# Reordered steps of two attention stages, and slab halves subtracted in pieces

**Profile.** The page is one execution under the profiler, slowest core; times in us unless marked ns, Lnnn a source line. Parts: engine busy times, 40 slices in busy tenths (PEclk is TensorE's granted clock), DMA queues, the critical chain, the costliest instruction groups (busy, mean ns, idle before and its releaser), DMA issues.

```text
span 799.0 us, 28678 instructions
## 1 busy us (share of the span) xinstructions
PE 695.8 (87%) x10377; PEld 594.7 (74%) x10378; DVE 549.6 (69%) x1706; ACT 411.1 (51%) x986; POOL 352.5 (44%) x367
## 2 busy tenths in 40 slices
PE   7899989997766899779999898855799999999992
PEld 4788877786665888357787777632699999999991
DVE  4466787998684666737888999874366656666561
ACT  2566666766434666226666555542354454544540
POOL 1255565776652222337777656455032323323222
PEclk8999999999899999989999999976999999999997
DMA  4344244342335465414444334113323223232221
GB/s 159 117 137 140 79 128 127 118 126 93 107 129 164 157 190 179 132 41 155 153 150 151 91 111 138 42 48 120 115 49 54 42 45 53 46 53 41 44 28 20
DMA packets 53258, 81.33 MB, mean 102 GB/s; under 512 B 7728, under 2 KB 42672, under 8 KB 52912
## 3 DMA queue, kind: packets, MB, share of 16 engines
q1 hardware_dynamic: 40448, 55.50, 23.2%
q0 software_dynamic: 12144, 24.06, 12.2%
q10 hardware_dynamic: 576, 0.53, 0.2%
HBM read 51.79 MB, written 28.28 MB: 100 GB/s over the span
## 4 chain that ended last, share of the span: by engine, by line
PE 48%; DVE 24%; DMA 8%; issue 8%; POOL 7%; ACT 2%; SPq 1%; ACTq 0%; DVEq 0%; POOLq 0%
PE bank L1751 16%; PE bank L1776 13%; DVE bank L1001 5%; DVE work L1024 3%; PE bank L1738 3%; DMA work<-in_slab 3%; POOL rstd L598 2%; PE bank L1496 2%; POOL arena L606 2%; PE bank L1459 2%; DMA work<-xg 2%; PE bank L1558 2%; PE bank L1470 2%; PE bank L1518 1%; POOL work L625 1%
## 5 line engine op out<-in xcount | busy, mean ns | idle before, releaser
L1751 PE MATMUL bank<-work,arena 128*128 128x128 bf16 x2436 | 194.6, 221 | 0.0
L1776 PE MATMUL bank<-arena,work 128*128 x1077 | 174.2, 273 | 2.0 <-DVE work L1414 1.2
L1751 PEld LDWEIGHTS bank<-work,arena 128*128 x2436 | 163.6, 99 | 6.0
L664 POOL DMA_INDIRECT out_x<-work,x x39 | 61.3, 1571 | 169.4 <-DVE work L1360 153.4
L1001 DVE TENSOR_REDUCE bank<-bank 128x4 f32<-128x512 f32 x128 | 83.0, 694 | 37.5 <-PE bank L1483 20.0
L949 ACT ACTIVATE work<-bank,b 128x128 f32<-128x128 f32 x156 | 44.6, 369 | 108.1 <-PE bank L1751 108.1
L1776 PEld LDWEIGHTS bank<-arena,work 128*128 128x128 bf16 x1077 | 90.5, 98 | 7.8 <-issue 2.6
L598 POOL TENSOR_TENSOR rstd<-vareps,mhalf 128x1 f32<-128x1 f32 x64 | 38.6, 603 | 107.7 <-DVE vareps L982 107.4
L648 POOL DMA_INDIRECT xg<-work,slot_pair x64 | 63.4, 991 | 45.5 <-issue 20.7
L606 POOL TENSOR_TENSOR arena<-work,arena 128x384 bf16<-128x384 f32 (+1 forms) x52 | 71.1, 1390 | 27.0 <-PE bank L1483 25.6
L804 ACT ACTIVATE work<-bank 128x512 f32<-128x512 f32 x128 | 66.1, 602 | 19.2 <-PE bank L1528 19.2
(11 more groups left out here) (177 smaller groups left out, 1502.1 us busy)
## 6 DMA issues: line engine op xcount, KB each, us to landing
work<-in_slab SPq DMA_DIRECT2D x32, 512.0 KB, 4.5
work<-in_slab SPq DMA_DIRECT2D x32, 192.0 KB, 2.7
work<-xg SPq DMA_DIRECT2D x48, 128.0 KB, 2.0
y<-work POOLq DMA_DIRECT2D x24, 256.0 KB, 2.6
work<-xg SPq DMA_DIRECT2D x40, 130.0 KB, 2.2
work<-in_ctxT SPq DMA_DIRECT2D x32, 128.0 KB
xg<-blank SPq DMA_DIRECT2D x32, 128.0 KB, 2.7
x<-in_x SPq DMA_DIRECT2D x16, 128.0 KB, 2.5
```

The costliest lines, as they stand in the source:

```text
L664: pool.indirect_dma_start(out, bass.IndirectOffsetOnAxis(ap=whom[:, j:j + 1], axis=0), yrow[j % 4 // 2][:, j % 2, :], None, compute_op=ALU ...
L1751: i = pe.matmul(to, column(w, c, e, most, P), v, start=(k == 0 and q == 0), stop=(k == KT - 1 and q == 2))
L1776: i = pe.matmul(bank[6 + j.par][:, 0:D], a, column(w, c, e, most, D), start=(k == 0 and q == 0), stop=(k == nk - 1 and q == 2))
```

**Starting point.**

| | before |
|---|---|
| time, median of 3 runs | 801.79 us (794.36 to 801.79) |
| profiled execution | 800.72 us, span 799.0 us, granted TensorE clock 0.95 |
| TensorE matmul busy | 695.8 us (87%) |
| VectorE busy | 549.6 us (69%) |
| ScalarE busy | 411.1 us (51%) |
| GpSimd busy | 352.5 us (44%) |
| DMA | 81.33 MB, mean 102 GB/s |
| chain that ended last, by engine | PE 48%, DVE 24%, DMA 8%, issue 8%, POOL 7%, ACT 2% |

**Task.**

```python
x = x + jnp.tanh(g_xattn[0]) * _L0_xattn_ref(_layernorm(x), ctx_1024, ctx_1024, ...)   # 16 heads, causal
x = x + jnp.tanh(g_ffn[0]) * _L0_ffn_ref(_layernorm(x), ...)     # 16 experts, top 2, hidden 128, and a shared expert
x = x + jnp.tanh(g_xattn[1]) * _L1_xattn_ref(_layernorm(x), ctx_1024, ctx_1024, ..., mask_BxS_ik0)
x = x + jnp.tanh(g_ffn[1]) * _L1_ffn_ref(_layernorm(x), ...)     # 8 experts, top 2, hidden 1024

# inside an attention
logits = jnp.einsum('bqhd,bkhd->bhqk', qh, kh) * scale
attn = jax.nn.softmax(logits, axis=-1)
out = jnp.einsum('bhqk,bkhd->bqhd', attn, vh).reshape(B, Tq, D)
return out @ Wo + bo

# inside an expert stage
logits = jnp.einsum('bsd,de->bse', x, router_w) + router_b
topk_scores, topk_idx = jax.lax.top_k(logits, TOP_K)
```

**Modification.** Five things are done at once. On GpSimd, a step begins with the subtractions, then come the scatters, which wait for the value product of the tile before (`pe_pv`), then in layer 1 the gather (fetch), then the powers, and then the low part of the rows, which is now made one step ahead of its scatter (`rows_made`, `rows_sent`). On TensorE, ranking and routing stand in front of the turned maxima instead of at the end of the step. On VectorE, logits and the rank's reading stand between the score maxima and the division, and the parts of the choice move to other steps. The halves ahead of layer 0 go to two places, two in each of the steps 0 to 4 and one each in steps 7 and 8, instead of one in each of twelve steps. The subtraction of a staged half is cut into pieces of at most 512 columns: two pieces for a half of 1024 columns in layer 1, one piece for a half of 384 in layer 0; the halves ahead are not cut.

```diff
@@ -156,7 +156,9 @@
     return slice(half * SLAB[L] // 2, (half + 1) * SLAB[L] // 2)
 
 
-AHEAD = {step: (10 + k // 2, k % 2, k) for k, step in enumerate((0, 1, 2, 3, 4, 8, 9, 10, 11, 12, 13, 14))}
+AHEAD = {}
+for k in range(12):
+    AHEAD.setdefault(k // 2 if k < 10 else k - 3, []).append((10 + k // 2, k % 2, k % 2 if k < 10 else 0, k // 2 if k < 11 else 6))
 ALONE = {9: (9, 0, T + 8), 11: (9, 1, T + 8), 13: (7, 0, T + 9), 15: (7, 1, T + 9)}
 
 
@@ -180,16 +182,21 @@
     return isinstance(t.v, int) and t.v in steps
 
 
-LATE = 13
-ROWS_LAST = {16: (9, 10), 17: (11, 12), 18: (13, 14, 15)}
-
-
-def rows_at(t):
-
-
-    if t.v in ROWS_LAST:
-        return [Tile(0, k) for k in ROWS_LAST[t.v]]
-    return [t.plus(-7)] if inside(t, -7) else []
+LATE = 14
+MADE_LAST = {16: (10, 11), 17: (12, 13), 18: (14, 15)}
+SENT_LAST = {16: (9, 10), 17: (11, 12), 18: (13, 14, 15)}
+
+
+def rows_made(t):
+
+
+    return [Tile(0, k) for k in MADE_LAST[t.v]] if t.v in MADE_LAST else [t.plus(-6)] if t.v >= 6 else []
+
+
+def rows_sent(t):
+
+
+    return [Tile(0, k) for k in SENT_LAST[t.v]] if t.v in SENT_LAST else [t.plus(-7)] if t.v >= 7 else []
 
 
 def pair_of(q):
...
@@ -466,13 +477,14 @@
                     c = slab_half(L, half)
                     need(sp, lo_ok[half], n)
                     if L:
-                        sp.wait_ge(ahead_lo, len(AHEAD))
+                        for place, done in enumerate(ahead_lo):
+                            sp.wait_ge(done, 7 - 2 * place)
                     sp.dma_start(stage[:, c], A[f"slab{L}"][tile][:, c]).then_inc(stage_in[half], 16)
 
             def load_ahead_stage(step):
-                tile, half, k = AHEAD[step]
-                need(sp, ahead_lo, k)
-                sp.dma_start(stage[:, slab_half(1, 1)], A["slab1"][tile][:, slab_half(1, half)]).then_inc(ahead_in, 16)
+                for tile, half, place, k in AHEAD[step]:
+                    need(sp, ahead_lo[place], k)
+                    sp.dma_start(aside[place], A["slab1"][tile][:, slab_half(1, half)]).then_inc(ahead_in[place], 16)
 
             def load_wat(L, n):
                 i = "qkvo".index(n)
...
+                        piece = slice(first, min(first + 512, c.stop))
+                        i = pool.tensor_tensor(wlo[L][:, tile, piece], stage[:, piece], whi[L][:, tile, piece], ALU.subtract)
+                    i.then_inc(lo_ok[half], 1)
 
             def split_ahead(step):
-                tile, half, k = AHEAD[step]
-                c = slab_half(1, half)
-                pool.wait_ge(ahead_hi, k + 1)
-                pool.tensor_tensor(wlo[1][:, tile, c], stage[:, slab_half(1, 1)], whi[1][:, tile, c], ALU.subtract).then_inc(ahead_lo, 1)
+                for tile, half, place, k in AHEAD[step]:
+                    c = slab_half(1, half)
+                    pool.wait_ge(ahead_hi[place], k + 1)
+                    pool.tensor_tensor(wlo[1][:, tile, c], aside[place], whi[1][:, tile, c], ALU.subtract).then_inc(ahead_lo[place], 1)
 
             def split_shared(half):
                 c = slice(half * NS // 2, (half + 1) * NS // 2)
@@ -682,7 +697,7 @@
                     fetch(Tile(0, 2))
 
                 def attend(t, L=L):
-                    rows = rows_at(t)
+                    made, sent = rows_made(t), rows_sent(t)
                     if inside(t, -1) and t.v < T:
                         pool.wait_ge(pe_s, 4 * (T * L + t.v) + 1)
                         split_lo(L, t.v - 1)
@@ -690,17 +705,21 @@
                             split_ahead(t.v - 1)
                         if L == 0 and t.v in (6, 7):
                             split_shared(t.v - 6)
+                    if t.v < T:
+                        need(pool, pe_pv, T * L + t.v if t.v else 0)
+                        for k in sent:
+                            scatter(L, k)
+                    if L and inside(t, 3):
+                        fetch(t.plus(3))
                     if inside(t, 2):
                         power(0, t.plus(T * L + 2))
                     if inside(t, -2) and t.v < T:
                         power(1, t.plus(T * L - 2))
                     if t.v == T:
                         power(1, t.plus(T * L - 1))
-                    for k in rows[:1]:
-                        if not (L and k.v >= LATE):
+                    if t.v < T:
+                        for k in made:
                             low_rows(L, k)
-                    if L and inside(t, 3):
-                        fetch(t.plus(3))
                     if t.v == T - 1:
                         power(1, t.plus(T * L - 1))
                         split_lo(L, t.v)
@@ -708,13 +727,16 @@
                         for k in {T: (13, 14), T + 1: (15,)}.get(t.v, (t.v - 3,)):
                             if 0 <= k < T:
                                 low_turned(Tile(0, k))
-                    for i, k in enumerate(rows):
-                        if i and not (L and k.v >= LATE):
-                            low_rows(L, k)
-                        scatter(L, k)
-                        if L == 0 and t.v == T + 2:
-                            for q in LEFT[i] + (LEFT[i + 1] if i == 2 else []):
-                                shared_low(q)
+                    if t.v >= T:
+                        for i, k in enumerate(sent):
+                            if k.v >= made[0].v and not (L and k.v >= LATE):
+                                low_rows(L, k)
+                            scatter(L, k)
+                            if L == 0 and t.v == T + 2:
+                                for q in LEFT[i] + (LEFT[i + 1] if i == 2 else []):
+                                    shared_low(q)
+                        if sent[-1].v < made[-1].v and not (L and made[-1].v >= LATE):
+                            low_rows(L, made[-1])
                 tiles(pool, T + LAG, T + LAG, 0, attend, gate)
                 if L == 0:
                     tiles(pool, SLOT_TILES[0] // 2, 2, 2, store_y)
...
 
             def split_ahead(step):
-                tile, half, k = AHEAD[step]
-                act.wait_ge(ahead_in, 16 * (k + 1))
-                act.activation(whi[1][:, tile, slab_half(1, half)], stage[:, slab_half(1, 1)], ACT.Copy).then_inc(ahead_hi, 1)
+                for tile, half, place, k in AHEAD[step]:
+                    act.wait_ge(ahead_in[place], 16 * (k + 1))
+                    act.activation(whi[1][:, tile, slab_half(1, half)], aside[place], ACT.Copy).then_inc(ahead_hi[place], 1)
 
             act.wait_ge(gate_in, 16)
             act.activation(tgate[:], gates[:], ACT.Tanh).then_inc(set_ok, 1)
...
                     if t.v == T:
                         xnT_copy(1, L, t.plus(-2))
-                    if L and t.v >= 7 and (t.v % 2 or t.v >= T):
-                        fade({T: 10, T + 1: 12, T + 2: 14}.get(t.v, t.v - 7))
-                    last = 0 if t.v < T else len(rows) if L else 1
-                    for k in rows[:last]:
-                        high_rows(L, k)
+                    if L and t.v >= 6 and (t.v % 2 == 0 or t.v >= T):
+                        fade({T: 10, T + 1: 12, T + 2: 14}.get(t.v, t.v - 6))
+                    if L and t.v >= T:
+                        for k in rows:
+                            high_rows(L, k)
                     if L == 0 and t.v >= T:
+                        high_rows(L, rows[0])
                         shared(pair_of(2 * (t.v - T) + 2))
-                        for k in rows[1:2]:
-                            high_rows(L, k)
+                        if rows[1].v < T - 1:
+                            high_rows(L, rows[1])
                     if inside(t, -1) and t.v < T:
                         inverse_sums(L, t.plus(-1))
                     if L == 0 and inside(t, 1):
...
@@ -1192,6 +1218,10 @@
 
                     if inside(t, 0):
                         scores(L, t)
+                    if t.v <= T and inside(t, -3):
+                        logits(L, t.plus(-3))
+                    if t.v % 2 == 0 and 6 <= t.v <= T:
+                        last(t.v - 6, 2)
                     if L and inside(t, 1):
                         queries(t.plus(1))
                     if inside(t, -1) and t.v < T:
@@ -1204,40 +1234,32 @@
                         moments(1, L, t.plus(-2), (x_ok, t.v + T * L - 1))
                     if inside(t, 2):
                         normalise(0, L, t.plus(2))
-                    if inside(t, -1) and t.v < T - 1:
+                    if inside(t, -1):
                         residual(L, t.plus(-1))
                     if inside(t, -2) and t.v < T:
                         normalise(1, L, t.plus(-2))
-                    if inside(t, -1) and t.v >= T - 1:
-                        residual(L, t.plus(-1))
                     if step_is(t, T - 1, T):
                         moments(1, L, t.plus(-1), (x_ok, t.v + T * L))
                     if L == 0 and t.v == T:
                         shared(pair_of(0))
-                    if t.v < T:
```

(68 more changed lines are left out.)

**Predicted.** It took a loop through TensorE, VectorE, GpSimd and ScalarE, one turn per token-tile step, to bound both attention stages, not one busy engine. Sum: 801.8 - 12 - 7 - 8 + 12 + 21 = 808 us, range 788 to 828.

**Outcome.** The kernel now needs 6.4% more time.

The changed kernel takes 847.69 us (median of 10 runs, 844.28 to 852.5) against 795.33 us (791.08 to 801.79) for the kernel before on the same chip: a ratio of 1.0644, with a 95% interval of 1.0605 to 1.0683. By the ratio it is slower by 51 us (the two medians lie 52 us apart), and it is beyond the range of 788 to 828 us.

What follows compares the result with a forecast made beforehand.

Steps and rivals of the forecast that it cites:

- gains of 27 us: Savings claimed in the attention stages: 12 us and 7 us in layer 0, 8 us in layer 1.
- The gather's delay: Layer 1: gather in front of the power makes it about 1.9 us later in 13 loop steps, counted as 21 us lost.
- Two halves ahead per step: Layer 0, steps 0 to 4: one more subtraction before the second load, about 2.3 us longer per step, 12 us lost.
- The division freed: Late layer 0: GpSimd's subtraction no longer holds up VectorE's last division, 1.8 us off some seven steps, 12 us gained.
- Routing off the end of the step: Some 30 steps: 0.5 us off each, half lost because VectorE takes logits before the division, 7 us gained.
- 8 us in layer 1 from shorter holds and earlier gathers: Layer 1: shorter holds and gathers that come in time, 8 us gained.
- The chances: Whole kernel: 0.27 for faster by over 1%, 0.31 for within 1%, 0.42 for slower by over 1%.
- The faster way out: Gather's delay and second load hide under existing loop waits, all three gains stay: about 780 us; faster by over 1%: 0.27.

**Why the time rose by 51 us where 6 us were forecast.**

The main cause is the gather of layer 1, which GpSimd now issues between VectorE's combination and its own power. Put back behind the powers, and nothing else undone, the kernel takes 811.6 us instead of 847.7; put in front of the powers alone, in the kernel before, it makes 841.2 us of 797.4. Two steps of the prediction failed: it put nothing for TensorE's clock, which cost some 22 us, and it counted gains of 27 us, of which in sum none came. (The forecast started from 801.8 us, the median of three runs; over ten runs the kernel before takes 795.3 us.)

- **The gather's delay: right in mechanism, too small by half.** The prediction saw that the gather can begin only when the combination of the step is done, so that the power comes 1.9 us later on the loop of 13 steps, and priced that at 21 us. In one step that was read, the power comes 2.2 us later. Measured with TensorE's clock held up, the delay costs 20 us over layer 1's steps. What the prediction did not price is the clock: TensorE now waits 2.1 to 3.0 us for the normalised tile in 12 of the steps (34.6 us in all, 4.4 us before), its granted clock in layer 1's steps falls from 0.99 to 0.85, and the 16 score matmuls behind the wait take 2.02 us instead of 1.08, at 1.2 instead of 2.4 GHz. Filling the wait with 40 small matmuls on zeros brought the clock back to 1.00 and the kernel from 847.7 to 827.3 us, with the delay still there. So the term of 21 us was about 43 us, half delay and half clock. The Trainium skill, page "TensorE: Matmul & The Clock Gate", "Part 1: The HAM clock gate", says that the clock is set by how busy TensorE has been recently; the trace agrees, with 0.85 granted beside the waits and 1.00 when they were filled.
- **Two halves ahead per step: right.** 12 us were forecast for five early steps of layer 0, because one more subtraction stands in front of a load that the chain already runs through. With the gather put back, the kernel was 14.1 us slower than the kernel before on the same chip; with one half per step again as well, 2.5 us slower, which makes 11.6 us. In the profiles steps 1 to 7 of layer 0 took 80.4 to 87.2 us with two halves per step and 73.7 us with one, so the size is known to a few us only. The chain shows two subtractions of 4.18 us together and then a load of 6.22 us, where it was one of 2.10 us and a load of 5.60 us.
- **The division freed: true of the operation, false of the time.** 12 us were forecast for seven late steps of layer 0. The division's last operation did fall, from 18.4 to 10.7 us in the sum over layer 0. But the late steps (8 to 14) took 81.9 us in all after 82.3 us before. The subtraction now starts with the step, and there VectorE is still at the choice of experts; two of its operations on 32 columns rose from 0.19 us to 0.95 and 0.84 us beside it, and the score maxima behind them start later. TensorE then waits 1.57 us in front of the turned maxima, and four matmuls behind this wait take 2.00 us, 1.06 us without the hold. With the subtraction of the late tiles cut to 8 columns, two of these steps fell from 13.5 to 10.7 us, about half of it by the hold and half by the clock. The prediction looked for what the subtraction would no longer stand beside, and not for what it would newly stand beside. The Trainium skill, page "SBUF — State Buffer", "SBUF: two separate sides", says that a VectorE operation with two SBUF inputs and a GpSimd operation that reads SBUF take turns, the later one waiting for the whole of the earlier; the trace agrees for these operations, which took 0.95 and 0.84 us beside two subtractions of 0.92 us each and ended just behind them.
- **Routing off the end of the step, and 8 us in layer 1 from shorter holds and earlier gathers: not seen.** The 7 us and 8 us did not come. VectorE waits 5.8 us more for the routing results in layer 0 (what that costs the steps was not measured), and layer 1 with the gather put back takes 167.6 us where the kernel before takes 163.0. There too the hold moved: with the gather put back, the division's last operation takes 6.0 us in sum over layer 1's steps instead of 13.4 us, but an operation of the choice on two columns takes 7.3 us instead of 0.8 us, 5.03 us of it in one step, where it ends only with the last of four pieces of the subtraction (4.48 us together). That step takes 17.8 us and its neighbours about 11. What gain there is lies at the end: from the last scores of layer 1 to the end it takes 280.9 us instead of 285.0. With the gather and the early halves both put back, everything else of the change gives a ratio of 1.0022 (0.999 to 1.0054), that is, nothing that can be told from noise: the 4 us at the end are lost again, mostly in layer 1's steps (168.1 us there).
- **The chances** stood on gains of 27 us, of which the sum of the runs shows none, against losses that were named, one of them at half its price. The faster way out, put at about 780 us if both losses hide, comes to 774.8 us by the prediction's own terms (801.8 less 27).

Not tried: routing and logits put back alone, and the 512-column pieces alone. No run parts their shares; together with the other parts they come to nothing that can be measured.

**What to carry to other kernels.**

Before an operation is moved forward in an in-order queue, look for what it has to wait for: whatever stands behind it inherits that wait, and if that is a link in the loop, the delay is paid in every turn. Price a new wait on TensorE twice, once as time and once as the clock that the matmuls behind it then get. When a blocking operation is moved away from one victim, look in the timeline for who runs at its new place: here two subtractions, 1.80 us together, held up two operations of 0.19 us in front of the maxima, and with the clock that TensorE lost behind them the late steps came out as long as before.

**What the runs showed of the hardware.**

- With a wait of 2.1 to 3.0 us in 12 of layer 1's steps TensorE's granted clock over these steps was 0.85; with 2.40 us of matmuls on zeros in each wait it was 1.00, and the clock had cost about as much time (22.6 us) as the delay (20.3 us).
- A gather of two 128-row transfers costs GpSimd about 2.8 to 3.0 us: a copy of 0.18 to 0.24 us, a gap of 0.28 to 0.51 us, and two issues of 1.02 and 0.95 us with 0.31 us between them.
- VectorE operations on 32 columns that normally take 0.19 us took up to 0.95 us beside two GpSimd subtractions of 0.92 us each, and 0.23 and 0.19 us when these were cut to 8 columns. One on 2 columns, 0.17 us in the kernel before, took 5.03 us beside four GpSimd subtractions of 512 columns, 1.14 to 1.16 us each, and ended with the last of them.
